# A decoder layer whose self-attention stacks are built in two halves, with places drawn anew

**Profile.** How to read it: one execution, slowest core, us unless ns; L and a number is a source line. 1 busy time by engine, 2 the same in 40 slices (tenths; PEclk the granted TensorE clock), 3 DMA queues, 4 the chain that set the end, 5 groups by cost and what they waited for, 6 DMA issues and landing times.

```text
span 850.6 us, 19128 instructions
## 1 busy us (share of the span) xinstructions
PE 760.8 (89%) x7690; PEld 611.0 (72%) x7690; DVE 573.5 (67%) x946; ACT 405.2 (48%) x618; POOL 374.0 (44%) x598
## 2 busy tenths in 40 slices
PE   4798778899999999999999989999998999888995
PEld 4565655677787877778777878878777777655775
DVE  2436266778677777778677777777776678767455
ACT  2224434555555555455555455454555444455531
POOL 3414532326264553636264553546354456312453
PEclk9889799999999999999999999999999999999998
DMA  8985667764757475765757474765566562560000
GB/s 187 156 150 101 87 90 100 101 89 78 97 80 113 61 109 70 113 88 85 102 67 113 67 109 66 113 88 94 71 78 101 76 106 49 84 76 2 15 13 26
DMA packets 72903, 73.80 MB, mean 87 GB/s; under 512 B 8240, under 2 KB 66416, under 8 KB 72816
## 3 DMA queue, kind: packets, MB, share of 16 engines
q1 hardware_dynamic: 71952, 71.53, 55.9%
q10 hardware_dynamic: 864, 1.05, 0.6%
HBM read 17.43 MB, written 4.19 MB: 25 GB/s over the span
## 4 chain that ended last, share of the span: by engine, by line
PE 69%; DVE 19%; issue 3%; ACT 3%; DMA 2%; POOL 2%; SPq 0%; ACTq 0%; POOLq 0%; DVEq 0%
PE general L468 19%; DVE row_max L779 11%; PE general L627 10%; PE summed L580 9%; PE logit L562 5%; PE general L652 5%; PE score L535 5%; PE score L548 4%; PE score L537 4%; PE general L596 3%; PE score L539 2%; DMA stack_ks<-p_lo 2%; DVE p_lo L762 2%; PE general L603 1%; PE general L590 1%
## 5 line engine op out<-in xcount | busy, mean ns | idle before, releaser
L779 DVE TENSOR_REDUCE row_max<-score 128x4 f32<-128x1024 f32 (+1 forms) x251 | 273.9, 1091 | 129.1 <-PE score L548 85.7
L712 ACT ACTIVATE probs<-logit 128x768 f32<-128x768 f32 (+1 forms) x250 | 229.1, 917 | 173.7 <-PE logit L562 172.0
L896 POOL TENSOR_SCALAR_AFFINE_SELECT probs<-probs 128x512 f32<-128x512 f32 x128 | 82.1, 643 | 136.6 <-ACT probs L712 136.6
L627 PE MATMUL general<-t_hi_x,gate_up 128*128 128x256 f32 x384 | 96.9, 291 | 2.2 <-DVE t_lo_x L753 1.9
L627 PE MATMUL general<-t_lo_x,gate_up 128*128 128x256 f32 x384 | 92.8, 281 | 0.0
L705 ACT COPY o_un<-summed 128x256 f32<-128x256 f32 x128 | 47.8, 373 | 65.6 <-PE summed L580 64.2
L627 PEld LDWEIGHTS general<-t_hi_x,gate_up 128*128 128x128 f32 x384 | 73.3, 191 | 3.6 <-DVE t_lo_x L753 2.2
L627 PEld LDWEIGHTS general<-t_lo_x,gate_up 128*128 128x128 f32 x384 | 73.5, 191 | 0.0
L468 PE MATMUL general<-t_hi_x,w_hi 128*128 128x256 f32 x192 | 60.2, 314 | 12.8 <-POOL t_lo_x L881 11.2
L535 PE MATMUL score<-stack_kc,stack_qc 48*128 48x256 f32 x448 | 56.4, 330 | 12.1 <-DVE row_max L779 8.3
L580 PE MATMUL summed<-probs,values_c 128*32 128x256 f32 x960 | 63.4, 381 | 2.0 <-ACT probs L712 2.0
(11 more groups left out here) (156 smaller groups left out, 1894.2 us busy)
## 6 DMA issues: line engine op xcount, KB each, us to landing
stack_qs<-p_hi SPq DMA_DIRECT2D x66, 128.0 KB, 4.4
stack_ks<-p_hi SPq DMA_DIRECT2D x66, 128.0 KB, 4.3
stack_qc<-p_hi SPq DMA_DIRECT2D x60, 128.0 KB, 4.2
stack_kc<-p_hi SPq DMA_DIRECT2D x60, 128.0 KB, 4.1
stack_qs<-p_lo SPq DMA_DIRECT2D x34, 128.0 KB, 5.2
stack_ks<-p_lo SPq DMA_DIRECT2D x34, 128.0 KB, 5.3
landed_ctx<-ctxt_dram SPq DMA_DIRECT2D x16, 256.0 KB, 4.7
rows<-x_dram SPq DMA_DIRECT2D x16, 256.0 KB, 5.3
```

What stands on the lines that cost most here:

```text
L627: last = nc.tensor.matmul(two(bank)[:, c, :], gate_up[:, int(kind == "up"), k, h * P:(h + 1) * P], part[:, k, :], start=(k == 0 and part i ...
L712: nc.scalar.activation(probs[:, PAIR_AT[step], :, 0:width], sides[SIDE[step]][:, :, 0:width], ACT.Exp, scale=CROSS_SCALE if what == "c" el ...
L779: nc.vector.tensor_reduce(dst, src, AX, ALU.max, negate=True).then_inc(sem["row_max"], 1)
L896: nc.gpsimd.affine_select(out=blocks, in_=blocks, compare_op=ALU.is_ge, fill=0.0, base=0, pattern=[[0, 2], [0, 2], [1, P]], channel_multip ...
```

**Starting point.**

| | before |
|---|---|
| median of 3 runs | 860.24 us (857.44 to 864.05) |
| profiled execution: its own time, its span | 852.33 us, 850.6 us |
| TensorE matmuls (PE) busy | 760.8 us, 89% |
| VectorE (DVE) busy | 573.5 us, 67% |
| ScalarE (ACT), GpSimd (POOL) busy | 405.2 us, 374.0 us |
| chain that ended last, largest parts | PE 69%, DVE 19% |
| mean granted TensorE clock | 0.982 |

**Reference program.**

```python
qkv = x @ w_qkv                                    # 16 heads, 3 x 16 features each
attn = softmax(where(causal, q @ k.T / 16, -1e30))
x = layernorm(x + (attn @ v) @ w_o)                # self-attention
attn = softmax((x @ Wq.T + bq) @ (ctx @ Wk.T + bk).T / 4)
x = layernorm(x + (attn @ (ctx @ Wv.T + bv)) @ Wo.T + bo)   # cross-attention
x = layernorm(x + (silu(x @ wg.T) * (x @ wu.T)) @ wd.T)     # feed-forward
```

**Change tried.** The self stacks are copied in two halves of four pairs. The columns of the self query and key weights are permuted (`by_half`), so that the first 64 partitions of a projection hold pairs 0 to 3. For sequence 0 all copies of the first halves are issued before those of the second, which have semaphores of their own, and the scores wait for the second half at pair 4. For later sequences both halves count on one semaphore, awaited at the first pair. The matmuls in FILLED go, and many places are new.

```diff
-FILLED = {("transpose", "x1", 1, 0): 8, ("transpose", "x1", SEQS - 1, 0): 8}
+FILLED = {}
-    ("split", "x"): ("s", -12.35), ("project", "sq"): ("s", -10.4), ("project", "sk"): ("s", -5.6), ("value", "sv"): ("s", -0.6),
+    ("split", "x"): ("s", -13.35), ("project", "sq"): ("s", -11.4), ("project", "sk"): ("s", -5.6), ("value", "sv"): ("s", -0.6),
...
-    ("output", "s"): ("s", 22.4), ("norm", "s"): ("s", 22.6), ("transpose", "x1"): ("s", 26.65), ("project", "cq"): ("s", 28.8),
+    ("output", "s"): ("s", 22.4), ("norm", "s"): ("s", 24.6), ("transpose", "x1"): ("s", 26.65), ("project", "cq"): ("s", 28.8),
...
-    ("project", "sq"): {0: -4.3, 1: -8.05, 2: -8.6, 13: -11.2, 14: -7.4, 15: -4.5}, ("project", "sk"): {0: -1.3, 1: -8.4, 2: -7.5, 15: -3.3},
+    ("project", "sq"): {0: -4.3, 1: -8.05, 2: -9.6, 3: -7.4, 13: -11.2, 14: -7.4, 15: -4.5},
+    ("project", "sk"): {0: -3.3, 1: -8.4, 2: -5.5, 15: -3.3}, ("value", "sv"): {1: -6.6, 2: -6.6, 12: 0.7, 13: -1.5, 14: 0.9, 15: -2.2},
...
+        out["stacked_" + what[1] + BUFFER[what[0], n]] = 96 if what[0] == "c" or n == 0 else 192
+        if (what[0], n) == ("s", 0):
+            out["second_" + what[1]] = 96
...
+        def self_stack(eng, step, blk, s, tile, part):
+            what, n = step[1:3]
+            b, row, rows_of = what[1] + BUFFER[what[0], n], s * SLOT + blk * HD, P // 2
+            name = "second_" + what[1] if part and n == 0 else "stacked_" + b
+            eng.dma_start(stacks[b][row:row + HD, part * 4:part * 4 + 4, :].bitcast(f32),
+                          tile[part * rows_of:(part + 1) * rows_of, s, :].bitcast(f32)).then_inc(sem[name], 16)
...
+                                if what[0] == "s":
+                                    if n or (s, part) != (1, "hi"):
+                                        self_stack(sp, step, blk, s, tile[place], 0)
+                                    if n:
+                                        self_stack(sp, step, blk, s, tile[place], 1)
                                     continue
...
+                if step == ("project", "sk", 0, 0):
+                    for other, at in (("sq", 0), ("sk", 1)):
+                        for blk in range(3):
+                            for s in range(2):
+                                tile = p_hi if BLOCKS[other[1]][blk] == "hi" else p_lo
+                                self_stack(sp, ("project", other, 0, 0), blk, s, tile[at], 1)
...
+                    if (what, n, i) == ("s", 0, PAIRS // 2):
+                        for w in "qk":
+                            pe.wait_ge(sem["second_" + w], 96)
...
+                        if (freed[1][0], freed[2]) == ("s", 0):
+                            act.wait_ge(sem["second_" + freed[1][1]], 96)
...
-                                nc.scalar.dma_start(stacks[b][row:row + HD, :, :].bitcast(f32),
-                                                    dst[:, 1, :].bitcast(f32)).then_inc(sem["stacked_" + b], 16)
+                                self_stack(nc.scalar, step, blk, 1, dst, 0)
...
+    def by_half(w):
+        return w.reshape(w.shape[:-1] + (2, HD, 2, PAIRS // 2)).swapaxes(-3, -2).reshape(w.shape)
...
-    mats = [by_dimension(qkv[0]), by_dimension(qkv[1]), qkv[2], a["L0_attn_w_o"], by_dimension(wq), by_dimension(wk), wv, wo]
+    mats = [by_half(by_dimension(qkv[0])), by_half(by_dimension(qkv[1])), qkv[2], a["L0_attn_w_o"], by_dimension(wq), by_dimension(wk), wv, wo]
```

More of the change, by code:

```diff
@@ L58 @@
 PLACES = {
[4 rows of a table removed]
[4 rows of a table added]
     ("normalise", "c", 0): ("c", 19.5), ("normalise", "c", 1): ("c", 20.51), ("turn", "c"): ("c", 21.4), ("output", "c"): ("c", 22.4),
     ("norm", "c"): ("c", 22.4), ("transpose", "x2"): ("c", 26.5), ("gate", "", 0): ("c", 28.6), ("up", "", 0): ("c", 30.5),
[3 rows of a table removed]
[3 rows of a table added]
 }
 ELSEWHERE = {
[6 rows of a table removed]
-    ("gate", "", 1): {0: 28.75, 1: 30.65, 2: 30.95, 12: 30.85, 13: 29.7, 14: 28.7, 15: 25.75},
-    ("up", "", 1): {0: 30.55, 12: 32.4, 13: 30.75, 14: 28.75, 15: 25.75}, ("gate", "", 2): {3: 33.4, 12: 32.6, 13: 31.7, 14: 29.7, 15: 25.8},
-    ("up", "", 2): {3: 33.9, 13: 31.75, 14: 29.75, 15: 25.85}, ("down", ""): {2: 35.7, 13: 32.9, 14: 30.9, 15: 25.9},
-    ("norm", "y"): {0: 36.6, 13: 32.95, 14: 33.0, 15: 28.85}, ("split", "ctx"): {0: -20, 1: -12.5, 12: -10.55, 14: -10.3, 15: -10.6},
[6 rows of a table removed]
-    ("low", "", 2): {0: 27.4, 1: 26.8, 3: 28.9, 12: 27.9, 14: 27.4, 15: 26.9}, ("part", "", 0): {14: 30.4, 15: 27.0},
-    ("part", "", 1): {1: 29.9, 2: 30.9, 14: 30.55, 15: 27.1}, ("part", "", 2): {0: 31.7, 2: 31.8, 3: 31.7, 14: 30.6, 15: 27.2},
[6 rows of a table added]
+    ("gate", "", 1): {0: 28.75, 1: 29.65, 2: 30.95, 12: 30.85, 13: 29.7, 14: 28.7, 15: 25.75},
+    ("up", "", 1): {0: 30.55, 12: 32.4, 13: 30.75, 14: 28.75, 15: 25.75}, ("gate", "", 2): {3: 33.4, 12: 32.6, 13: 31.7, 14: 29.7, 15: 25.8},
+    ("up", "", 2): {3: 33.9, 13: 31.75, 14: 29.75, 15: 25.85}, ("down", ""): {2: 35.7, 13: 32.9, 14: 30.8, 15: 25.9},
+    ("norm", "y"): {0: 36.6, 13: 32.95, 14: 31.9, 15: 28.85}, ("split", "ctx"): {0: -20.6, 1: -12.5, 2: -13.2, 12: -10.55, 14: -11.3, 15: -10.6},
[8 rows of a table added]
+    ("low", "", 2): {0: 28.6, 1: 26.8, 2: 23.9, 12: 27.9, 13: 25.7, 14: 27.6, 15: 26.9},
+    ("part", "", 0): {2: 35.4, 12: 31.9, 13: 32.9, 14: 30.4, 15: 27.0}, ("part", "", 1): {1: 29.9, 2: 30.9, 12: 27.7, 14: 30.55, 15: 27.1},
+    ("part", "", 2): {0: 31.5, 2: 31.8, 3: 31.7, 12: 30.9, 13: 29.9, 14: 30.6, 15: 27.2},
 }
@@ L185, in signals @@
     if kind == "project":
-        out["stacked_" + what[1] + BUFFER[what[0], n]] = 96
+        out["stacked_" + what[1] + BUFFER[what[0], n]] = 96 if what[0] == "c" or n == 0 else 192
+        if (what[0], n) == ("s", 0):
+            out["second_" + what[1]] = 96
     if kind == "mask" or (kind, what) == ("scores", "c"):
@@ L418, in _ @@
                             for blk in range(3):
-                                if BLOCKS[what[1]][blk] != part or (what[0], n, s, part) == ("s", 0, 1, "hi"):
+                                if BLOCKS[what[1]][blk] != part:
+                                    continue
+                                if what[0] == "s":
[3 more added lines that the diff above has]
+                                        self_stack(sp, step, blk, s, tile[place], 1)
                                     continue
@@ L690, in _ @@
                         act.wait_ge(sem["high"], AFTER[step, "high"])
-                        b = what[1] + BUFFER[what[0], n]
                         for blk in range(3):
                             if BLOCKS[what[1]][blk] == "hi":
-                                row = SLOT + blk * HD
-                                nc.scalar.dma_start(stacks[b][row:row + HD, :, :].bitcast(f32),
-                                                    dst[:, 1, :].bitcast(f32)).then_inc(sem["stacked_" + b], 16)
+                                self_stack(nc.scalar, step, blk, 1, dst, 0)
                 if (kind, what) == ("value", "sv"):
```

**Predicted.** It took the kernel to be bound by TensorE's wait for the first stacks, then by TensorE itself. It summed -2.5 + 2 - 4 to about -4.5 us, so 856 us against 860.24, range 846 to 867.

**Outcome.** The kernel now needs 1.0% more time.

The changed kernel takes 867.46 us (median of 4 runs, 866.96 to 867.78) against 858.84 us for the kernel before, run beside it: a ratio of 1.0104, 95% interval 1.0061 to 1.0146. The change costs about 1%, and the time lies just above the range that was given (846 to 867).

The account below looks back on a forecast made before the run.

Parts of the forecast that it names:

- at most 2.5 us were to be won: At the start, first scores need only half of every copy, so at most TensorE's 2.50 us wait goes: -2.5 us.
- The doubled copies were to cost 2 us at sequence 1: Sequence 1's stack copies, doubled at 0.6 us of SyncE's queue each, lie near the path to its scores: +2 us.
- the queue was said to have slack: In the steady stage SyncE's queue has slack and query stacks start one place earlier, so doubled copies count nothing.
- New places were to win back 4 us: From 120 to 720 us, some forty moved places win back a tenth of TensorE's some 40 us idle: -4 us.
- The strongest way to the other side: Doubled copies delay maxima and context loads, 7.2 us at start, some tenths in each of fifteen stages: 869 us.

**Why the prediction was wrong.**

The forecast was 856 us, a little faster; the kernel took 867.46 us against 858.84. The main cause of the measured outcome: every stack copy of the sequences 1 to 15 became two, each entry holds SyncE's queue about 0.6 us, at 2 KB as at 128 KB, so the stacks land later, TensorE waits for them, and its granted clock is low behind the waits. With the copies of sequences 1 to 15 made whole again and the places kept (sequence 0 still in halves, of even and odd pairs), the kernel took 859.14 us, 8.3 us less. The kernel before with six more 2 KB copies in the queue for each later self projection took 866.50 us against 859.06: the number of entries is the cost, not what they move.

- **At the start, at most 2.5 us were to be won by scores that wait for half of the copies only.** Right in kind, less sure in size. The wait of 2.50 us is gone, but it was no ceiling: the first scores started at 22.49 us in place of 26.52. Little of that lasts. Halves for sequence 0 alone, with the old places, made the kernel 0.22% faster (ratio 0.9978, 0.9956 to 0.9999), 1.9 us, and its trace does not show where they are kept.
- **The doubled copies were to cost 2 us at sequence 1.** At that spot it was about right: the scores of sequence 1 started at 43.01 us in place of 40.42, with a queue that issued without a pause. A part of these 2.59 us may be spread between executions: the kernel with extra copies for sequences 3 to 12 alone, up to there the same code as the kernel before, has them at 42.08 us. Against whole later copies half copies brought them 3.2 us later with the new places and 2.4 us with the old, and by the maxima of the fifth stage 0.5 and 3.7 us of that were left.
- **In the later stages the queue was said to have slack, and nothing was counted.** This step failed. It came from an average, and from the steady middle, where it holds by the trace: from the 11th to the 26th of the 32 stages the changed kernel keeps its distance to the one before (6.37 and 5.84 us). It does not hold at sequence 4, ahead of that stretch: TensorE waited 0.79 us for the last copy there, 0.28 us with whole copies, and the same 235 matmuls took 23.60 us against 21.96. Least of all does it hold where stages close up near the end. There the copies of sequence 15 took the queue 17.0 us in place of 9.0, TensorE waited 2.12 us for the last one and later 0.90 us for maxima whose copies went out right behind other stack copies, and the stretch with the same 745 matmuls took 83.0 us against 75.4 with whole copies. Only 2.7 of those 7.6 us are idle time; 4.94 us are matmuls at the lower clock (granted 0.94 in place of 1.00 over the stretch). The Trainium skill's page "TensorE: Matmul & The Clock Gate" (section "What's actually happening") says that the throttled state is the default and that activity releases it; this trace agrees, with matmuls 0.21 us apart after the 2.12 us wait where 0.11 is usual. In all, the doubled copies cost 9.6 us with the old places (868.10 against 858.52) and 8.3 us with the new (867.46 against 859.14), where 2 were counted; by the ratios, each to the kernel before run beside it, 1.1% and 1.4%.
- **New places were to win back 4 us, a tenth of TensorE's idle time.** This failed too: the new places on the kernel before, without the dropped fillers, gave a ratio of 1.0003 (0.9971 to 1.0035). The tenth was a guess, and idle time that no named wait carries is no ground for a gain.
- **The strongest way to the other side was a doubled queue that holds up the maxima and the context loads, 869 us.** The doubled queue is what happened, and the time was close, in part by luck: this way spread the cost as some tenths over each of fifteen stages, while the traces show it at the start, at sequence 4 and above all at sequence 15, and nothing in the steady stages. Maxima that came late were seen once (0.90 us); that context loads held anything up is not shown. In the sum the mechanism was priced at the start alone, and slower by over 1% had a chance of only 0.22.

With measured terms the sum comes out: -1.9 us for the halves of sequence 0, +9.6 for the doubled copies, 0 for the places, +7.7 us, against 8.6 measured.

What stays open: six more entries for each self projection of sequences 3 to 12 only cost 0.55% (0.18 to 0.92), of which the trace explains 2.2 us, at sequence 4; the rest has no cause. Whether the first halves can be had without the loss by issuing the second ones from another engine's queue was not tried.

**What to carry to other kernels.**

Count the entries of a DMA queue before splitting a copy: where an entry costs the same at 2 KB and at 128 KB, splitting doubles the queue's time, so split only the copies whose first half is awaited and leave the rest whole. The Trainium skill's page "DMA: Bandwidth & Descriptors" (section "Rules for kernel authors") advises against two transfers to disjoint partition halves, since they share the same DMA engines, and for one of 128 partitions. The copies here were split by the partitions that they read, and the 8 to 10 us that this lost point the same way, though the entries were their cause; the 1.9 us won at the first stacks are the exception. For a queue's slack look at the stage where its transfers are awaited soonest, not at the average, and price a short wait of TensorE with the slow matmuls that follow it.

**What the runs showed of the hardware.**

A wait of 2.12 us of an otherwise busy TensorE was followed by sixteen matmuls that took 3.37 us in place of 1.83, so the low clock cost another 1.5 us. Behind two shorter waits 2 us apart, 0.79 us for a copy and 0.83 us for row maxima, the changed kernel's clock was 0.93 over 24.4 us; with whole copies, behind 0.28 and 0.83 us, it stayed at 1.00 over the same matmuls. In the median a copy of 2 KB held SyncE's queue longer (0.65 us) than one of 64 KB or 128 KB (0.6 us). Executions of one kernel go with the granted clock: the kernel before took 852.23 us at 0.982 and 867.62 us at 0.957.
